# x transposed laid out by tiles in DRAM: half a tile is one piece of 8 KB for each partition instead of four of 2 KB

## The chip, the cores and the metric

The kernel runs on all 8 cores of one Trainium2 chip. Each core takes one of the 8 batch entries, with the same program and no exchange between cores. The metric is the device time in microseconds (us) of the slowest core; lower is better.

## The reference

The input x has the shape 8 x 8192 x 1024 in float32. Two layers are computed one after the other, each with a layer norm before it and one behind it:

```
x = x + layernorm(attn(layernorm(x)))
x = x + layernorm(ffn(layernorm(x)))

attn: q, k, v = x Wq, x Wk, x Wv  (16 heads of 64);  qp, kp = relu(q rw) + EPS, relu(k rw) + EPS
      kv = sum over all 8192 tokens of kp^T v;  out = (qp kv) / (qp . sum(kp) + EPS) Wo + bo
ffn:  xr, xk = mixes of x with the token before it
      out = sigmoid(xr Wr) * (relu(xk Wk)^2 Wv)
```

The sum over all tokens cuts the work in two: nothing of the attention's output can be made before k and v of the last token are done.

## The kernel before

Each core works on S = 8192 tokens. `NU` = 64 blocks of 128 tokens make `NT` = 16 tiles of `TT` = 512. The program has no scheduler: each engine's instructions stand in the order in which its function writes them, and the engines meet at semaphores.

**Start.** The weights wkT and wvT (8 chunks of 512 KB each) are loaded by SyncE's queue into `stg` (region RST), the first four blocks of x behind wkT. ScalarE sums each weight chunk (L882), VectorE centres it (L539), TensorE folds the random features into it (L226), and the two evict the folded weights.

**Stage A, by blocks of 128 tokens.** For block u TensorE makes k (`k_a`), v of block u - 3 (`v_a`) and adds to the sum over tokens (`kv_a`); all through `big` (L237). The left operand of k and v is x transposed, in bf16, of which three tiles fit: `XT[j % 3]` (regions RT0 to RT2). One tile serves four blocks. The matmuls of a tile's first block wait for its load:

```
246:                     pe.wait_ge(sem["xt%d" % (j % 3)], 32 * (j // 3 + 1))
```

x itself (not transposed, float32) comes by SyncE's queue into 8 slots of region RX; VectorE sums it (`x_sum`, L554), ScalarE sums its squares (`x_sq`, L901), and every fourth block gives four values of `rstd` (L909, L913). VectorE evicts k (`k_out`, L572, `k_max`, L580), ScalarE evicts v (`v_out`, L921). A pair of PSUM banks is given back to TensorE by the eviction three entries earlier in `PLAN`.

**The loads of x transposed.** They are issued by GpSimd, since its queue (the software one, q0) turns float32 into bf16 on the way. A tile comes in two halves of four chunks each, by `xt_load` (L1116). The tile for block u + 6 is issued behind GpSimd's addition for block u:

```
1163:                 if u % 4 == 2 and u >= 6:
1164:                     j = (u - 6) // 4
1165:                     if j + 3 < NT:
1166:                         g.wait_ge(sem["pv"], 4 * j + 4)
1167:                         xt_load(j + 3, XT[j % 3], "xt%d" % (j % 3))
```

Parts of the feed-forward weights (wvf, wr, wkf; L1181) go by the same queue.

**The stores of rstd.** After blocks 15, 31, 47 and 63 SyncE stores 16 columns of `rstd` to DRAM (`rsd`, L1282), 128 x 16 single values of 4 bytes. They are read back as a row that is the same for all partitions (`rB`, L1238). The loads of x go by the same queue (the hardware one, q1) as these stores.

**Stage B, by tiles of 512 tokens.** x transposed is loaded a second time, by the same `xt_load`, into `h1T`, scaled by GpSimd with `rB` (`h1_scale`, L1149), and multiplied with the folded q weights (L341); then come the output projection, both layer norms, and the feed-forward part (k: L475, v and r through L237).

Of the kernel before, what the change touches and what calls it, by code (L numbers as in the profile page):

```python
# [7 lines left out]
F32 = mybir.dt.float32  # L8
# [5 lines left out]
D = 1024  # L14
NCH = 8
EPS = 1e-6
LNEPS = 1e-5
TT = 512
# [26 lines left out]
def build_program(S, NT):  # L45
    nc = bass.Bass("TRN2", target_bir_lowering=False)
    NU = S // 128

    x_h = nc.dram_tensor("x", [S, D], F32, kind="ExternalInput").ap()
    xt_h = nc.dram_tensor("xt", [D, S], F32, kind="ExternalInput").ap()  # L50
    out_h = nc.dram_tensor("out", [S, D], F32, kind="ExternalOutput").ap()
    w_h = {nm: nc.dram_tensor(nm, [D, D], F32, kind="ExternalInput").ap()
           for nm in ("wqT", "wkT", "wvT", "wo", "wr", "wkf", "wvf")}
# [2 lines left out]
    bo_h = nc.dram_tensor("bo", [D], F32, kind="ExternalInput").ap()  # L56
    rsd_h = nc.dram_tensor("rsd", [S], F32).ap()
    xsv = x_h.rearrange("(n p) d -> p n d", p=128)
    xtv = xt_h.rearrange("(c p) t -> p c t", p=128)
    osv = out_h.rearrange("(n p) d -> p n d", p=128)  # L60
    rsv = rsd_h.rearrange("(n p) -> p n", p=128)

# [19 lines left out]
    with ExitStack() as ctx:  # L82
# [1016 lines left out]
        def gpsimd(g):  # L1099
# [13 lines left out]
            def xt_load(j, dst, sm):  # L1113
                for half in range(2):
                    hs = slice(4 * half, 4 * half + 4)
                    g.dma_start(dst[:, hs, :],  # L1116
                                xtv[:, hs, j * TT:(j + 1) * TT]
                                ).then_inc(sem[sm], 16)


            xt_load(0, XT[0], "xt0")
            g.memset(kac, 0.0).then_inc(sem["kz"], 1)
            g.wait_ge(sem["wst4"], 32)
            xt_load(1, XT[1], "xt1")

            g.wait_ge(sem["cen"], 16)
# [28 lines left out]
            for u in range(NU):  # L1155
                k_add(u)
                if u == 1:
                    xt_load(2, XT[2], "xt2")
# [4 lines left out]
                if u % 4 == 2 and u >= 6:  # L1163
                    j = (u - 6) // 4
# [7 lines left out]
                if 18 <= u < 54 and u % 3 == 0:  # L1172
# [3 lines left out]
                    if n == 4:  # L1176
                        g.wait_ge(sem["cen"], 32)
                    nm, dst, sm = (("wvf", WV, "wvl"), ("wr", WR, "wrl"),
                                   ("wkf", WF, "wfl"))[n // 4]
# [138 lines left out]
def _get_prog(S, NT):  # L1318
    key = (S, NT)
    if key not in _prog_cache:  # L1320
        _prog_cache[key] = build_program(S, NT)
    return _prog_cache[key]
# [38 lines left out]
```

## Time and profile before

| | |
|---|---|
| median of 3 runs | 1716.37 us (1713.07 to 1717.05) |
| the profiled execution, own time | 1713.64 us |
| its span on the slowest core (core 2) | 1711.9 us |
| spans of the 8 cores | 1700.2 to 1711.9 us |
| TensorE busy with matmuls | 1629.9 us, 95% of the span |
| VectorE, ScalarE, GpSimd busy | 59%, 55%, 20% |

A span runs from a core's first to its last instruction; the profiled execution's own time is 1.7 us above the span of its slowest core. Idle time of an engine that nobody waits for costs nothing. In the profile's counts of DMA packets the size is that of the bytes written: a piece of 2 KB of float32 that arrives as bf16 counts as 1 KB.

### The profile page before, as it was taken

The page shows a single profiled execution, that of the slowest core. Times are in us where ns is not written, and L with a number is a line of the kernel's source. Part 1 is how long each engine was busy: PE and PEld are TensorE (multiplying, and loading weights), DVE is VectorE, ACT ScalarE, POOL GpSimd, SP SyncE. Part 2 cuts the span into 40 slices and gives each one's busy share as a digit, 9 for nine tenths or more (in the row PEclk, how much of TensorE's full clock was granted, in tenths as well). Part 3 has the DMA queues.
Part 4 walks back from the last instruction along what each step waited for, and adds up shares of the span by engine and source line. Part 5 has one row for each costly group of instructions (what it writes and reads, how often), then busy time and mean ns, then how long its engine had stood idle before and what let it go on. Part 6 is the DMA issues. An engine that isn't in the chain of part 4 may idle for free.

```text
span 1711.9 us, 25242 instructions; the slowest of 8 cores (1700.2 to 1711.9 us)
## 1 busy us (share of the span) xinstructions
PE 1629.9 (95%) x7901; PEld 762.1 (45%) x8060; DVE 1018.1 (59%) x1439; ACT 935.2 (55%) x1620; POOL 338.5 (20%) x220
## 2 busy tenths in 40 slices
PE   2899999998999899999999999999999999999986
PEld 1445444443444344444444444444444444444433
DVE  4644443332324758677586776866768667686683
ACT  3545443332323557666576675756657567575553
POOL 1333443333324210110201101012010120101000
PEclk9999999998999999999999999999999999999998
DMA  9898879779651302432424324244242442423212
GB/s 251 187 261 126 179 141 127 139 113 117 147 86 32 56 7 50 130 87 67 130 50 130 99 56 132 47 129 116 43 132 44 130 126 39 128 42 123 99 26 98
DMA packets 148018, 180.74 MB, mean 106 GB/s; under 512 B 81072, under 2 KB 113840, under 8 KB 147888
## 3 DMA queue, kind: packets, MB, share of 16 engines
q1 hardware_dynamic: 110688, 138.75, 27.2%
q0 software_dynamic: 37200, 40.38, 19.7%
q8 instruction: 67, 1.10, 0.3%
q14 instruction: 63, 0.52, 0.1%
HBM read 168.58 MB, written 33.59 MB: 118 GB/s over the span
## 4 chain that ended last, share of the span: by engine, by line
PE 88%; DMA 4%; DVE 2%; issue 2%; ACT 2%; SPq 0%; DVEq 0%; POOL 0%; ACTq 0%; POOLq 0%
PE PS L237 60%; PE PS L475 12%; PE PS L341 12%; DMA RT<-xt 2%; DMA RX<-x 2%; PE PS L348 2%; PE PS L268 1%; DVE RV L788 1%; ACT junk L1011 1%; DVE RV L779 0%; ACT junk L997 0%; DVE RYF L737 0%; PE PS L410 0%; SPq L1222 0%; DVE RYF L572 0%
## 5 line engine op out<-in xcount | busy, mean ns | idle before, releaser
L475 PE MATMUL PS<-RV,RST 128*128 128x512 bf16 x1002 | 241.4, 382 | 11.6 <-DVE RV L779 8.6
L237 PE MATMUL PS<-RW,RT 128*128 128x512 bf16 x993 | 234.2, 387 | 13.8 <-DMA RT<-xt 10.4
L572 DVE SCALAR_TENSOR_TENSOR RYF<-PS,rstd,RKB 128x1024 bf16<-128x1024 f32 x64 | 82.1, 1283 | 273.2 <-PE PS L237 268.5
L237 PE MATMUL PS<-RV,RT 128*128 128x512 bf16 x1001 | 229.9, 379 | 3.2 <-DVE RV L546 2.1
L921 ACT ACTIVATE RYF<-PS,rstd 128x1024 bf16<-128x1024 f32 x64 | 71.2, 1113 | 286.0 <-PE PS L237 276.9
L237 PE MATMUL PS<-RWC,RW 128*128 128x512 bf16 x1004 | 222.6, 379 | 1.7 <-DVE RYF L737 0.7
L237 PE MATMUL PS<-RST,RV 128*128 128x512 bf16 x1004 | 222.4, 379 | 1.1
L237 PE MATMUL PS<-RWO,RT 128*128 128x512 bf16 x988 | 219.1, 379 | 1.1
L341 PE MATMUL PS<-RT,RWQ 128*128 128x512 bf16 x940 | 209.7, 379 | 1.1
L706 DVE TENSOR_TENSOR RYF<-PS,boB 128x1024 f32<-128x1024 f32 x64 | 78.4, 1225 | 214.5 <-PE PS L237 211.1
L1134 POOL TENSOR_TENSOR RKA<-RKA,RYF 128x1024 f32<-128x1024 f32 x64 | 141.9, 2217 | 290.2 <-DVE RYF L580 273.1
L1149 POOL TENSOR_TENSOR RT<-RT,rB 128x1024 bf16<-128x1024 bf16 x60 | 126.6, 2134 | 328.8 <-DVE RYF L759 275.9
L1116 POOL DMA_DIRECT2D RT<-xt x62 | 47.8, 772 | 581.4 <-PE PS L341 538.1
L475 PEld LDWEIGHTS PS<-RV,RST 128*128 128x128 bf16 x1024 | 100.6, 98 | 133.4 <-issue 15.2
L237 PEld LDWEIGHTS PS<-RWC,RW 128*128 128x128 bf16 x1024 | 100.1, 98 | 121.7 <-issue 1.1
L237 PEld LDWEIGHTS PS<-RV,RT 128*128 128x128 bf16 x1024 | 99.9, 98 | 121.9 <-issue 2.0
L237 PEld LDWEIGHTS PS<-RST,RV 128*128 128x128 bf16 x1024 | 100.2, 98 | 120.8
L237 PEld LDWEIGHTS PS<-RW,RT 128*128 128x128 bf16 x1024 | 98.9, 99 | 123.7 <-issue 21.5
L237 PEld LDWEIGHTS PS<-RWO,RT 128*128 128x128 bf16 x1008 | 98.6, 98 | 119.0
L341 PEld LDWEIGHTS PS<-RT,RWQ 128*128 128x128 bf16 x960 | 93.8, 98 | 112.6
L1090 ACT ACTIVATE RW<-PS 128x1024 bf16<-128x1024 f32 x64 | 65.5, 1023 | 138.9 <-PE PS L237 138.9
L797 DVE TENSOR_SCALAR RW<-PS 128x512 bf16<-128x512 f32 x128 | 88.3, 691 | 74.7 <-PE PS L475 73.2
(115 smaller groups left out, 1914.2 us busy)
## 6 DMA issues: line engine op xcount, KB each, us to landing
RX<-x SPq DMA_DIRECT2D x128, 512.0 KB, 8.5
out<-RYF SPq DMA_DIRECT2D x64, 512.0 KB, 6.4
RT<-xt POOLq DMA_DIRECT2D x62, 512.0 KB, 10.4
RST<-wkT SPq DMA_DIRECT2D x8, 512.0 KB, 15.4
RST<-wvT SPq DMA_DIRECT2D x8, 512.0 KB, 24.5
RST<-wqT SPq DMA_DIRECT2D x8, 512.0 KB, 28.0
RST<-wo SPq DMA_DIRECT2D x8, 512.0 KB, 20.7
rB<-rsd SPq DMA_DIRECT2D x16, 256.0 KB, 3.4
```

What stands on the lines that cost most here:

```text
L237: ins = pe.matmul(p[:, half * 512:(half + 1) * 512], lhs(kd), rhs(kd, half), start=(kd == 0), stop=(kd == NCH - 1))
L341: ins = pe.matmul(bank(b), WQ[:, kd, c * 128:(c + 1) * 128], (h1T1 if i == 1 else h1T)[:, kd, :], start=(kd == 0), stop=(kd == NCH - 1))
L348: pe.matmul(bank(b), ksbd[:, c, :], qn[:, c, :], start=True, stop=True).then_inc(sem["pn"], 1)
L475: ins = pe.matmul(bank(b), WF[:, kd, c * 128:(c + 1) * 128], xk[:, kd, :], start=(kd == 0), stop=(kd == NCH - 1))
L572: v.scalar_tensor_tensor(KP[:, u % KPR, :], pair(pair_no("K", u)), rstd[:, u:u + 1], bkB[:, :], OP.mult, OP.add).then_inc(sem["kst"], 1)
L706: v.tensor_tensor(YF[:, s % 2, :], pair(s % 2), boB[:, :], OP.add).then_inc(sem["ye"], 1)
L797: v.tensor_scalar(kact[:, c, :], bank(4 + (2 * c + 2) % 3), 0.0, None, OP.max).then_inc(sem["kr"], 1)
L921: sc.activation(VV[:, u % VR, :], pair(pair_no("V", u)), AF.Copy, scale=rstd[:, u:u + 1]).then_inc(sem["vev"], 1)
L1090: sc.activation(rr[:, s, :], pair(s % 2), AF.Sigmoid).then_inc(sem["sg"], 1)
L1116: g.dma_start(dst[:, hs, :], xtv[:, hs, j * TT:(j + 1) * TT]).then_inc(sem[sm], 16)
L1134: g.tensor_tensor(kac, kac, KP[:, u % KPR, :], OP.add).then_inc(sem["kacc"], 1)
L1149: g.tensor_tensor(buf[:, sl, :], buf[:, sl, :], rB[:, :].unsqueeze(1).broadcast_to([128, 2, TT]), OP.mult).then_inc(sem["h1s"], 1)
```

## The change

The host lays x transposed out by tiles: the array is [tile, partition, chunk x token] instead of [feature, token]. A partition's share of half a tile, 4 chunks of 512 tokens, is then one contiguous piece of 2048 float32 values (8 KB) in DRAM, where it was four pieces of 512 values (2 KB), 4 MB apart. `xt_load` describes source and target as 128 x 2048 instead of 128 x 4 x 512. The target in SBUF was contiguous before and is filled with the same values at the same places. The number, place and order of the instructions of every engine, and the bytes that are moved, stay as they are. Both uses of `xt_load` (stage A and stage B) change.

```diff
-    xt_h = nc.dram_tensor("xt", [D, S], F32, kind="ExternalInput").ap()
+    xt_h = nc.dram_tensor("xt", [S // TT, 128, NCH * TT], F32,
+                          kind="ExternalInput").ap()
...
-    xtv = xt_h.rearrange("(c p) t -> p c t", p=128)
...
             def xt_load(j, dst, sm):
                 for half in range(2):
                     hs = slice(4 * half, 4 * half + 4)
-                    g.dma_start(dst[:, hs, :],
-                                xtv[:, hs, j * TT:(j + 1) * TT]
+                    g.dma_start(dst[:, hs, :].rearrange("p c t -> p (c t)"),
+                                xt_h[j, :, 2048 * half:2048 * half + 2048]
                                 ).then_inc(sem[sm], 16)
...
-        m["xt"] = np.ascontiguousarray(np.asarray(xin[b], np.float32).T)
+        m["xt"] = np.ascontiguousarray(
+            np.asarray(xin[b], np.float32).reshape(NT, TT, NCH, 128)
+            .transpose(0, 3, 2, 1).reshape(NT, 128, NCH * TT))
```

## Rows read from the trace of the kernel before

**Rows 1.** The page of the slowest core: span, engines, DMA queues, chain.

```profile
span 1711.9 us, 25242 instructions; the slowest of 8 cores (1700.2 to 1711.9 us)
...
DMA packets 148018, 180.74 MB, mean 106 GB/s; under 512 B 81072, under 2 KB 113840, under 8 KB 147888
...
q0 software_dynamic: 37200, 40.38, 19.7%
...
PE 88%; DMA 4%; DVE 2%; issue 2%; ACT 2%; SPq 0%; DVEq 0%; POOL 0%; ACTq 0%; POOLq 0%
```

**Rows 2.** The chain of core 2 in order of time: start us, us, what.

```profile
9.46 31.47 DMA RX<-x
...
366.79 41.16 DMA RT<-xt
```

**Rows 3.** Spans and granted clocks of the cores.

```profile
core 0: 1700.2 us, clock 0.994
core 1: 1709.2 us, clock 0.989
core 2: 1711.9 us, clock 0.989
core 3: 1700.7 us, clock 0.993
core 4: 1702.5 us, clock 0.992
core 5: 1709.6 us, clock 0.990
```

**Rows 4.** Waits of TensorE on core 2, 45 to 530 us: total, times, longest.

```profile
PE PS L237 <- DMA RT<-xt: 6.7, 1, 6.7
PE PS L226 <- DVE RWC L539: 3.9, 2, 3.5
```

**Rows 5.** The same view of core 1, 360 to 440 us.

```profile
PE PS L237 <- DMA RT<-xt: 3.8, 1, 3.8
```

**Rows 6.** The same view of core 5, 360 to 440 us.

```profile
PE PS L237 <- DMA RT<-xt: 4.6, 1, 4.6
```

**Rows 7.** VectorE's timeline, core 2, 397 to 423 us: start, us, instruction, idle before.

```profile
397.76 1.28 DVE L572 SCALAR_TENSOR_TENSOR RYF<-PS,rstd,RKB 128x1024 bf16<-128x1024 f32 x1 [1.00 <-ACT rstd L913]
...
414.72 1.28 DVE L572 SCALAR_TENSOR_TENSOR RYF<-PS,rstd,RKB 128x1024 bf16<-128x1024 f32 x1 [14.15 <-PE PS L237]
...
422.08 1.28 DVE L572 SCALAR_TENSOR_TENSOR RYF<-PS,rstd,RKB 128x1024 bf16<-128x1024 f32 x1 [4.55 <-PE PS L237]
```

**Rows 8.** TensorE's timeline, core 2: the last matmuls before the stall.

```profile
400.74 0.61 PE L268 MATMUL PS<-RYF 128*128 128x128 bf16 x8
```

**Rows 9.** SyncE's timeline around the third store of rstd.

```profile
366.65 0.33 SPq L1232 DMA_DIRECT2D RX<-x  x1
367.34 0.38 SPq L1282 DMA_DIRECT2D rsd<-rstd  x1
374.01 30.99 SPq L1232 DMA_DIRECT2D RX<-x  x1
```

**Rows 10.** DMA issued 367.3 to 376 us: KB each, us to landing.

```profile
RX<-x SPq DMA_DIRECT2D x1, 512.0 KB, 51.7
rsd<-rstd SPq DMA_DIRECT2D x1, 8.0 KB, 56.3
```

**Rows 11.** DMA queues, 386 to 396 us: packets, MB, share of 16 engines.

```profile
q0 software_dynamic: 175, 0.24, 90.1%
q1 hardware_dynamic: 431, 0.00, 3.7%
```

**Rows 12.** DMA queues, 20 to 30 us.

```profile
q1 hardware_dynamic: 660, 2.41, 70.6%
q0 software_dynamic: 391, 0.38, 30.4%
```

**Rows 13.** DMA queues, 3 to 32.6 us.

```profile
q1 hardware_dynamic: 2003, 6.68, 70.9%
q0 software_dynamic: 984, 0.98, 29.2%
```

**Rows 14.** Waits of TensorE on core 2, 30 to 45 us.

```profile
PE PS L237 <- DMA RT<-xt: 3.7, 1, 3.7
```

**Rows 15.** Busy TensorE by stretches, core 2: us, busy, clock, DMA share, GB/s.

```profile
600.00:1600.00 1000.00, 994.35 (x4535) 1.00 0.34 87
```

## Prediction

> **What bounds the kernel now.** I read the page first. The chain that ended last is 88% TensorE and 4% DMA [rows 1]: an edit that touches only transfers can win what lies in those 4%, and no more unless a transfer hides behind another. The chain in order of time has just two long DMA pieces. One is a load of x at the start, 31.47 us from 9.46; the other is a load of x transposed that was issued at 366.79 and landed 41.16 us later, at 407.95 [rows 2]. The windows by stretch show the rest closed: from 600 to 1600 us TensorE is busy 994.35 us of 1000, with the DMA engines at 0.34 [rows 15], so in stage B a faster load of x transposed meets nobody who waits. What is to be won lies before 600 us.
>
> Next the cores. Core 2 takes 1711.9 us, cores 1 and 5 take 1709.2 and 1709.6, but cores 0, 3 and 4 only 1700.2 to 1702.5 with the same program [rows 3]. The waits of TensorE show why: on core 2 it waits 6.7 us for x transposed in stage A, on cores 1 and 5 3.8 and 4.6 us [rows 4 to 6]; the same view of cores 0, 3 and 4 has no such row in that stretch. The stall costs more than it lasts. VectorE evicts k once per block, and two evictions stand 422.08 - 414.72 = 7.36 us apart behind the stall, but 414.72 - 397.76 = 16.96 us across it [rows 7]. So one stall takes 16.96 - 7.36 = 9.6 us: 6.7 of waiting, and 2.9 in which TensorE works at a lower granted clock after its rest. That is just about core 2's distance to core 4 (9.4).
>
> Why is this one load late? At 367.34, half a microsecond behind it, SyncE issues the third store of rstd, 2048 single values on queue q1, which takes 56.3 us to land; the load of x behind it takes 51.7 us, and its issue alone holds SyncE for 30.99 us [rows 9, 10]. From 386 to 396 us the two queues get 431 packets of the store and 175 of q0 through, while q0's packets are in flight for 90.1% of all engine time: 0.901 x 160 / 175 = 0.82 us each [rows 11]. The same kind of packet takes 0.304 x 160 / 391 = 0.124 us at 20 to 30 us [rows 12]. So a packet of x transposed costs a turn between slow packets of the store, and there are 64 of them on each engine for a tile (2 halves x 128 partitions x 4 pieces / 16 engines).
>
> **The change part by part.** (a) Packets. The 64 half loads (32 tiles: 16 in stage A, 16 in stage B) lose 384 packets each: q0 falls from 37200 to 37200 - 24576 = 12624 [rows 1]. The issues on GpSimd stay 64.
>
> (b) Engine time of a tile. No piece of 8 KB exists in the trace; bounds come from its neighbours. 2 KB pieces take 124 ns; q1's pieces (nearly all 4 KB, 3.65 KB in the mean) take 0.706 x 160 / 660 = 171 ns [rows 12]. An 8 KB piece takes no less than 171 ns, and, if cost went with bytes alone, 4 x 124 = 496 ns. The line through the two points has (171 - 124) / 1.65 = 28 ns per KB and gives 171 + 4.35 x 28 = 293 ns, which I take because both points are measured in the same crowded stretch. A tile then costs an engine 16 x 293 = 4.7 us instead of 64 x 124 = 7.9: 3.2 us less, between 0 (bytes alone) and 5.2 (171 ns).
>
> (c) The start. From 3 to 32.6 us the queues fill 70.9 + 29.2% of the engines [rows 13], so engine time is what the chain's load of x waits for. q0 has passed 984 of the tile's packets by then, 61 of 64 an engine. With the change the tile's 16 packets pass early and weights and x follow; before the last chunk of wkT an engine spends 4.7 us on the tile instead of 61 x 0.124 = 7.6. The whole start moves forward by 2.9 us, between 0 and 4.9 (16 x 0.171 = 2.7). TensorE's own wait of 3.7 us there [rows 14] goes, but it lies beside the chain through x, so it is not added. First chunks of wkT come later, since a turn of q0 now takes 8 KB; the last one decides.
>
> (d) The stall at 401 us. TensorE was ready at 401.3 (its last matmul starts at 400.74 and lasts 0.61) [rows 8], 34.6 us after the issue; the load took 41.2. It need only be 16% quicker. With a quarter of the turns, landing is between 41.2 / 4 = 10.3 us and, if bytes decide, 41.2 again. I take turns, by the 0.82 us a packet above: 16 turns at about 0.64 us (41.2 / 64) plus 0.17 for the longer piece is some 13 us. The stall and its 2.9 us of clock go whole: 9.6 on core 2, and by the same working 3.8 + 2.9 on core 1 and 4.6 + 2.9 on core 5, which brings these to 1702.3, 1702.5 and 1702.1. The slowest core is then 4 or 1 at 1702.5: 9.4 us less than now.
>
> The Trainium skill, "DMA: Bandwidth & Descriptors", section "Queues, rings and completion order", says that each DMA engine takes turns between its queues a whole packet at a time. By that rule fewer packets are fewer turns behind the store, and the trace agrees so far as rows 11 show packets that cost 0.82 us where they cost 0.124 elsewhere.
>
> (e) What is late next. With the stall gone, VectorE wants x of block 56 at its eviction of k 50, 397.76 + 3 x 7.36 = 419.8, plus 1.2 us: 421.0. Before, that load was issued at 374.01 and landed at 425.7 [rows 9, 10], 4.7 us too late. VectorE idles 4.55 us per block [rows 7], so even then nearly all is absorbed before TensorE's pair is wanted. And the queue in front of it drains faster: q0 has 160 packets per engine at hand in these 50 us (two tiles, two weight parts), and 64 afterwards. I cost it at nothing; without that cover it is a few tenths.
>
> (f) Stage B: nothing, by TensorE's 994 of 1000 us.
>
> **The sum.** On the slowest core of the profiled execution: 9.4 + 2.9 = 12.3 us, 1711.9 to 1699.6; its own time 1713.64 to 1701.3. The median of the runs shown is 2.7 us above the profiled execution, which gives 1704.
>
> **The rivals.** *Bytes decide, or the hardware cuts the pieces up.* Then neither term moves and the time is 1716. The long packet times of rows 11 can as well be a memory kept busy by single-value writes, which would slow 8 KB in proportion. Against it: two pieces of different size in rows 12 don't cost in proportion to bytes (171 ns for 3.65 KB, 124 for 2).
> The Trainium skill speaks for this rival in "DMA: Bandwidth & Descriptors", section "Specifications": transfers reach line rate from 512 B, which pieces of 2 KB had passed already. By that the sum would be zero.
>
> *Only the start wins.* Bytes decide beside the store, turns elsewhere: the tile's 3.2 us make the stall 3.5 instead of 6.7, as clock and stall still cost; 1716 - 2.9 - 3.2 = 1710.
>
> *Long pieces push others back (slower).* While a tile is in flight q0 puts 8 KB against q1's 4 KB in a turn. A load of x or a weight that shares its turns is 16 x (0.293 - 0.124) = 2.7 us later. It decides where a load has less than that in hand, plus the 4.55 us that VectorE idles: block 56 above, if its landing moves from 425.7 to 428.4. Then x_sum is 7.4 us late, VectorE 2.8 us, TensorE about 1 to 3 us; and if the stall stayed beside it, the time would be 1719 or, with the clock's 2.9 us again, 1722. Against it: cores 0, 3 and 4 run without stall and show no wait for x.
>
> **How the numbers follow.** Forecast (stall and start both win) 0.64, its own range 1698 to 1709; only the start 0.12; no change 0.18; slower 0.06. The low end has both terms at their best, and the 2.7 us by which the median lies above the profiled execution as part of the stall: 1716.4 - 9.6 - 4.9 - 2.7 = 1699, and 2 us, half the scatter of the runs shown, below it. The high end reaches into "no change". Runs of this kernel can tell 0.3% (5 us) from nothing: below 1711.2 is faster. Forecast whole and most of "only the start" lie there: 0.73 faster; 0.21 same; 0.06 slower.
>
> **What would show it.** Packets of q0 12624 and those under 2 KB 113840 - 32768 = 81072. The load of the tile at 366 us lands in under 20 us; no wait for x transposed between 360 and 440 us on any core; cores within 4 us of each other. At the start the chain's x lands near 38 instead of 40.9. Wrong if the packets don't fall, if the landing stays near 40, or if VectorE waits for x around 420.

## Result and the profile after

The changed kernel takes 1701.46 us, median of 4 runs (1699.86 to 1706.26), against 1716.71 (1713.07 to 1717.51) for the kernel before on the same chip: a ratio of 0.9918, 95% interval 0.9896 to 0.994. The forecast was 1704 us, with 1698 to 1709 for the case in which start and stall both win. The time came out close. An execution can fall into a slower state, in which the cores of a die show a lower granted clock, and all medians and ratios here are of the executions outside it. Both places where time was to be won, the start and the stall near 400 us, gave their share. But the reason that the prediction gave, fewer and larger pieces, is not what made the gain in time: pieces of the old size at other places in DRAM give the same, as the experiments show.

The page of the changed kernel (core 5, its slowest), the lines that answer to [rows 1]:

```profile
span 1700.8 us, 25401 instructions; the slowest of 8 cores (1693.3 to 1700.8 us)
...
DMA packets 123442, 180.74 MB, mean 106 GB/s; under 512 B 81072, under 2 KB 81072, under 8 KB 123312
...
q0 software_dynamic: 12624, 40.38, 16.5%
...
PE 92%; DVE 2%; ACT 2%; issue 2%; DMA 1%; DVEq 0%; SPq 0%; ACTq 0%
```

q0's packets fell to 12624 and those under 2 KB to 81072, both exactly as worked out. TensorE's share of the chain rose from 88% to 92%, and DMA's fell from 4% to 1%. What is left of DMA in the chain is no longer a load of x or of x transposed: in the chain in order of time (start us, us, what) it is a chunk of wkT at the start.

```profile
5.30 18.27 DMA RST<-wkT
```

The stall is gone. VectorE's evictions of k on core 5, which answer to [rows 7] (start us, us, instruction, idle before), keep their step of 7.35 us across the block that had waited:

```profile
392.54 1.28 DVE L573 SCALAR_TENSOR_TENSOR RYF<-PS,rstd,RKB 128x1024 bf16<-128x1024 f32 x1 [1.00 <-ACT rstd L914]
399.89 1.28 DVE L573 SCALAR_TENSOR_TENSOR RYF<-PS,rstd,RKB 128x1024 bf16<-128x1024 f32 x1 [4.55 <-PE PS L238]
407.24 1.28 DVE L573 SCALAR_TENSOR_TENSOR RYF<-PS,rstd,RKB 128x1024 bf16<-128x1024 f32 x1 [4.55 <-PE PS L238]
```

No core has a wait of TensorE for x transposed between 45 and 530 us any more. The start is shorter too. The line of the eviction of k tells it: the first of its 64 instructions starts at 43.6 us on core 2, where before it was 50.7, and the last at 508.1 instead of 525.0. First the changed kernel, then the kernel before (durations of one in ns, then the first and last start in us):

```profile
L573 DVE SCALAR_TENSOR_TENSOR RYF<-PS,rstd,RKB x64: 1277/1284/1285, 43.6 to 508.1; 128x1024 bf16<-128x1024 f32 x64
```

```profile
L572 DVE SCALAR_TENSOR_TENSOR RYF<-PS,rstd,RKB x64: 1266/1284/1285, 50.7 to 525.0; 128x1024 bf16<-128x1024 f32 x64
```

So on core 2 the start gives 7.1 us and the stretch from first to last eviction (474.3 us before, 464.5 after) gives 9.8. The turn between the stages gives 1.6 more: the first y_out (L707, before L706) follows the last eviction of k by 42.5 us, before by 44.1. That step is either 42.4 to 42.5 or about 44 us, by core, in both kernels, and where it is 44 TensorE's clock falls to its lower level (1.2 GHz) for a moment just there: the granted clock of core 2 was 0.89 from 560 to 575 us before, and 1.00 from 545 to 555 us after, where core 0, with 44.1, had 0.83. As both kernels have cores of either kind, these 1.6 us are not counted for the layout. Together that is 18.5 of the 18.6 us by which core 2's span fell (1711.9 to 1693.3).

The slowest core gained less, since part of it was lost again in stage B:

```profile
core 2: 1693.3 us, clock 0.993
core 3: 1693.3 us, clock 0.993
core 4: 1700.7 us, clock 0.988
core 5: 1700.8 us, clock 0.988
```

Core 5 took from 552.6 to 1623.4 us, 1070.8 us, from its first y_out to its last, and core 2 from 550.6 to 1616.0, 1065.4 us: the 5.4 us lie in stage B, where core 5's granted clock was 0.99 from 600 to 1600 us and core 2's 1.00. In the kernel before core 2 took 1065.6 us for the same stretch, so stage B gave nothing. In the profile of the same kernel on another chip (below) all cores lie between 1692.8 and 1695.9 us.

**Half of the engines trailed.** One reading that the prediction had not made carries the rest. A load raises its semaphore 16 times, as many as there are DMA engines, and the trace holds these times; they are read here as one for each engine that is through with its share. For the last chunk of wkT on core 2, in us:

```
before  19.8 20.1 20.2 20.2 20.5 20.6 21.6 22.5 25.4 28.2 28.5 28.8 29.9 30.1 31.1 32.4   mean 25.0
after   24.8 25.1 25.2 25.2 25.3 25.4 25.4 25.4 25.4 25.4 25.5 25.5 25.7 25.7 26.1 26.2   mean 25.5
```

Before, eight engines were through by 22.5 us and the last at 32.4. After, all are through within 1.4 us. A wait ends with the last of the 16, and here that last one came 6.2 us sooner, while the mean did not move forward: the tile's two halves now pass ahead of this chunk (they landed at 25.4 and 39.6 us before, and at 16.1 and 21.2 after).

The chain of the kernel before ran through the third load of x. Its completions on core 2:

```
before  25.5 25.8 25.8 25.9 26.2 26.4 26.6 28.3 32.2 37.6 37.9 37.9 39.8 39.8 40.3 40.9   mean 32.3
after   29.3 29.5 29.6 29.7 29.7 29.8 29.9 29.9 29.9 29.9 30.0 30.0 30.1 30.2 30.2 30.4   mean 29.9
```

Here the mean did move, by 2.4 us, and the last by 10.5. The engine time of the tile matches the mean. From 3 to 45 us on core 2 (packets, MB, share of 16 engines), first before, then after:

```profile
q0 software_dynamic: 1056, 1.05, 23.2%
```

```profile
q0 software_dynamic: 295, 1.08, 16.2%
```

That is 9.7 us of each engine's time before and 6.8 after, 2.9 less. The rest of the 10.5 us is the evening out of the engines. The means over 16 engines on which the prediction built ([rows 12, 13]) cannot show it. Of the 10.5 us the first eviction of k moved by 7.1, since the chain now runs through wkT.

### The profile page after: what moved, and what is told of

Same layout as the page of the kernel before. It is cut to its first block, busy times and chain, and to the rows that moved or that the text cites. A ratio compares the mean times of both kernels' runs of the same rounds, so it can differ in the third digit from the quotient of the medians.

```text
span 1700.8 us, 25401 instructions; the slowest of 8 cores (1693.3 to 1700.8 us)
## 1 busy us (share of the span) xinstructions
PE 1641.5 (97%) x8060; PEld 762.8 (45%) x8060; DVE 1015.8 (60%) x1439; ACT 935.4 (55%) x1620; POOL 326.0 (19%) x220
## 2 busy tenths in 40 slices
DMA packets 123442, 180.74 MB, mean 106 GB/s; under 512 B 81072, under 2 KB 81072, under 8 KB 123312
## 3 DMA queue, kind: packets, MB, share of 16 engines
q0 software_dynamic: 12624, 40.38, 16.5%
## 4 chain that ended last, share of the span: by engine, by line
PE 92%; DVE 2%; ACT 2%; issue 2%; DMA 1%; DVEq 0%; SPq 0%; ACTq 0%
PE PS L238 63%; PE PS L476 12%; PE PS L342 12%; PE PS L269 2%; PE PS L349 2%; DMA RST<-wkT 1%; DVE RV L789 1%; ACT junk L1012 1%; DVE RV L780 0%; ACT junk L998 0%; DVE RYF L738 0%; PE PS L227 0%; DVE RYF L573 0%; ACT junk L902 0%; PE PS L411 0%
## 5 line engine op out<-in xcount | busy, mean ns | idle before, releaser
L238 PE MATMUL PS<-RWO,RT 128*128 128x512 bf16 x1008 | 225.5, 385 | 0.0
L707 DVE TENSOR_TENSOR RYF<-PS,boB 128x1024 f32<-128x1024 f32 x64 | 78.4, 1225 | 218.6 <-PE PS L238 216.8
L1117 POOL DMA_DIRECT2D RT<-xt x62 | 34.9, 565 | 577.3 <-PE PS L342 541.9
## 6 DMA issues: line engine op xcount, KB each, us to landing
RST<-wvT SPq DMA_DIRECT2D x8, 512.0 KB, 17.2
RST<-wo SPq DMA_DIRECT2D x8, 512.0 KB, 12.9
```

What stands on the lines that cost most here:

```text
L238: ins = pe.matmul(p[:, half * 512:(half + 1) * 512], lhs(kd), rhs(kd, half), start=(kd == 0), stop=(kd == NCH - 1))
L707: v.tensor_tensor(YF[:, s % 2, :], pair(s % 2), boB[:, :], OP.add).then_inc(sem["ye"], 1)
L1117: g.dma_start(dst[:, hs, :].rearrange("p c t -> p (c t)"), xt_h[j, :, 2048 * half:2048 * half + 2048]).then_inc(sem[sm], 16)
```

## The experiments

Each is timed against the kernel before on its own chip, whose median was 1711.70 us for tiled_2k, pad_4k, first_8k and rest_a_8k, 1718.92 for chunk_pad, pad_256, cheap_store and tiled_8k_pad, and 1711.03 for the three in the second table. So ratios are what compares. The changed kernel and pad_4k, each timed on two chips, differ by 0.0007 and 0.0013 in their ratios. "Completions" are those of the eighth wkT chunk on core 2, first to last of 16; "first k" is the first eviction of k on core 2; "late load" is the time from issue to landing of the second half of the tile that is loaded near 366 us, lowest to highest of the eight cores, and core 2's, in one execution of each kernel.

| kernel | pieces, step between them | us | ratio, 95% interval | completions | first k | late load | core 2 |
|---|---|---|---|---|---|---|---|
| before | 2 KB, 4 MB | 1716.71 | | 19.8 to 32.4 | 50.7 | 26.2 to 41.2 | 41.2 |
| changed | 8 KB | 1701.46 | 0.9918, 0.9896 to 0.994 | 24.8 to 26.2 | 43.6 | 10.3 to 17.7 | 12.9 |
| tiled_2k | 2 KB, 4 KB | 1698.73 | 0.9918, 0.9896 to 0.994 | 20.2 to 26.9 | 44.2 | 18.0 to 32.4 | 23.3 |
| pad_4k | 2 KB, 4.5 MB | 1696.50 | 0.9903, 0.9878 to 0.9929 | 21.2 to 24.7 | 42.0 | 15.2 to 29.3 | 19.1 |
| chunk_pad | 2 KB, 4 MB + 4 KB | 1699.97 | 0.9894, 0.9879 to 0.991 | 22.5 to 26.7 | 43.9 | 15.0 to 28.5 | 20.2 |
| pad_256 | 2 KB, 4 MB + 32 KB | 1709.59 | 0.9951, 0.9935 to 0.9968 | 19.8 to 29.2 | 46.7 | 20.5 to 38.7 | 25.7 |
| first_8k | tile 0: 8 KB | 1701.36 | 0.9935, 0.9916 to 0.9955 | 23.8 to 25.3 | 43.0 | 21.1 to 36.4 | 21.1 |
| rest_a_8k | tiles 1 to 15: 8 KB | 1704.37 | 0.995, 0.9931 to 0.997 | 20.4 to 30.9 | 50.6 | 10.2 to 21.1 | 17.2 |
| cheap_store | 2 KB, 4 MB | 1705.95 | 0.9927, 0.9912 to 0.9943 | 21.1 to 31.7 | 52.2 | 14.1 to 17.2 | 16.4 |
| tiled_8k_pad | 8 KB | 1698.06 | 0.988, 0.9865 to 0.9896 | 23.9 to 27.1 | 45.3 | 10.5 to 18.0 | 18.0 |

The late load scatters widely over the cores, and core 2 of the kernel before is its slowest, so a comparison of core 2 alone says too much there.

**Pieces or places: tiles in DRAM, but pieces of 2 KB.**

```diff
+    xtv = xt_h.rearrange("j p (k h t) -> j p k h t", k=4, h=2)
...
-                    g.dma_start(dst[:, hs, :].rearrange("p c t -> p (c t)"),
-                                xt_h[j, :, 2048 * half:2048 * half + 2048]
+                    g.dma_start(dst[:, hs, :],
+                                xtv[j, :, :, half, :]
...
-            .transpose(0, 3, 2, 1).reshape(NT, 128, NCH * TT))
+            np.asarray(xin[b], np.float32).reshape(NT, TT, 2, 4, 128)
+            .transpose(0, 4, 3, 2, 1).reshape(NT, 128, NCH * TT))
```

> x transposed by tiles in DRAM as after the change, but with the 8 chunks of a partition in the order 0 4 1 5 2 6 3 7, so that half a tile is again four pieces of 2 KB, now 4 KB apart instead of 4 MB. Packets as before (37200 on q0). If the number of pieces (turns) made the gain: all of it goes back, 1714 to 1717 us, first eviction of k at 50 to 51 us, a stall near 400 us. If it was the place of the rows in DRAM (32 KB and 4 MB apart, on which half of the DMA engines trailed in the kernel before): as after the change, 1699 to 1704 us, first eviction near 44 us, and all 16 completions of the eighth wkT chunk within some 2 us, where before they spread over 12.6 us.

Measured: 0.9918, the very ratio of the whole change, with q0's packets as before:

```profile
q0 software_dynamic: 37200, 40.38, 20.2%
```

The number of pieces is not what made the gain. Two effects of it remain, with the step of 4 MB gone from both. The late load lands after 18.0 to 32.4 us where the changed kernel has 10.3 to 17.7; TensorE asks for it only some 34 us after its issue, so this costs nothing. And on seven cores TensorE waits 0.2 to 2.2 us for x transposed near 69 us, where the changed kernel doesn't wait. The completions of wkT are spread over 6.7 us on core 2, half of what they were. The evictions, TensorE's waits for x transposed from 45 to 530 us and the late load's landing (min, median, max of its two halves), core 0:

```profile
L574 DVE SCALAR_TENSOR_TENSOR RYF<-PS,rstd,RKB x64: 1278/1284/1285, 44.1 to 510.7; 128x1024 bf16<-128x1024 f32 x64
PE PS L239 <- DMA RT<-xt: 2.1, 1, 2.1
DMA to landing us min/median/max: 17.1/24.6/32.1
```

**Only the rows' places: 4 KB more to each row.**

```diff
-    xt_h = nc.dram_tensor("xt", [D, S], F32, kind="ExternalInput").ap()
+    xt_h = nc.dram_tensor("xt", [D, S + 1024], F32, kind="ExternalInput").ap()
```

> The layout of before, but each row of x transposed is 4 KB longer in DRAM (36 KB from one feature to the next instead of 32 KB). Pieces of 2 KB, 4.5 MB apart. Turns: as before, 1714 to 1717 us, first eviction of k at 50 to 51 us. Place in DRAM by the power of two: as after the change or nearly, 1699 to 1706 us, engines in step. A locality of another kind (one open region for a whole tile) would give as before here and as after in the run with 2 KB pieces by tiles.

Measured: 0.9903, all of the gain in time, with the shape of every DMA as it was. Core 2:

```profile
L572 DVE SCALAR_TENSOR_TENSOR RYF<-PS,rstd,RKB x64: 1266/1284/1286, 42.0 to 506.1; 128x1024 bf16<-128x1024 f32 x64
DMA to landing us min/median/max: 7.8/13.5/19.1
```

A load of x transposed has two steps in DRAM that are powers of two: 32 KB from partition to partition and 4 MB from a partition's piece to its next. The row's padding changes both. The next kernel changes one.

**Only the step between a partition's pieces.**

```diff
-    xt_h = nc.dram_tensor("xt", [D, S], F32, kind="ExternalInput").ap()
+    xt_h = nc.dram_tensor("xt", [NCH, 128 * S + 1024], F32, kind="ExternalInput").ap()
...
-    xtv = xt_h.rearrange("(c p) t -> p c t", p=128)
+    xtv = xt_h[:, 0:128 * S].rearrange("c (p t) -> p c t", p=128)
```

> The layout of before, pieces of 2 KB, features 32 KB apart as before, but each block of 128 features (a chunk) is followed by 4 KB of padding: the four pieces of a partition are 4 MB + 4 KB apart instead of 4 MB. If the 4 MB between a partition's pieces made half of the engines trail: as with padded rows, 1696 to 1700 us, completions of the eighth wkT chunk within 4 us. If it is the 32 KB from partition to partition: as before, 1711 to 1717 us, completions spread over 10 us or more, first eviction of k at 50 to 51 us. Turns: as before too.

Measured: 0.9894; the partitions still lie 32 KB apart. Core 2:

```profile
L572 DVE SCALAR_TENSOR_TENSOR RYF<-PS,rstd,RKB x64: 1278/1284/1285, 43.9 to 511.0; 128x1024 bf16<-128x1024 f32 x64
DMA to landing us min/median/max: 10.7/15.5/20.2
```

So at the start it is the exact 4 MB between the four pieces of a partition. The start is 1.9 us longer than with padded rows (42.0), the completions are spread over 4.2 us instead of 3.5, and cores 0 to 7 wait 0.8 to 3.5 us for x transposed near 69 us, where with padded rows only core 1 waits (1.0): some of the cost may hang on the 32 KB, too.

**How much padding.** In `pad_256` the row is `S + 64` elements long.

> Rows padded by 256 bytes only (32 KB + 256 B from feature to feature). Place, if any break of the power of two is enough: 1696 to 1700 us as with 4 KB. Place, if the step has to reach another region of DRAM of some KB: as before or in between, 1704 to 1717 us.

Measured: 0.9951, about half of the gain. The cores fall apart: the first k of core 2 stands at 46.7 us, that of core 1 at 49.6, and core 1 stalls, as cores 3, 4 and 6 do (1.4 to 4.3 us). First the eviction on core 1, then TensorE's wait from 360 to 440 us, then the late load's landing:

```profile
L572 DVE SCALAR_TENSOR_TENSOR RYF<-PS,rstd,RKB x64: 1278/1284/1285, 49.6 to 521.0; 128x1024 bf16<-128x1024 f32 x64
PE PS L237 <- DMA RT<-xt: 3.3, 1, 3.3
DMA to landing us min/median/max: 15.5/26.6/37.7
```

With 256 bytes a row, chunks lie 4 MB + 32 KB apart. Why this step helps half and the smaller one, 4 MB + 4 KB, wholly is open. The two kernels differ in the partitions' step too, 32 KB + 256 B against 32 KB, and that may matter.

The Trainium skill, "DMA: Bandwidth & Descriptors", section "Latency and other measured facts", reports the same kind of thing for copies between DRAM tensors: a row pitch of 4 MiB at half the rate of 512 KiB, cured by 4 KB of padding and not by 192 B, with channels of the memory that coincide as an inference. The step there is the one from partition to partition. The runs here agree as to the 4 KB, for loads into SBUF with 4 MB between the pieces of a partition (0.9894). No run here has the 192 B: 256 B for each row put 32 KB between the chunks, and helped half (0.9951). No run here shows what goes on in the memory.

**The start alone, the rest of stage A alone.** The change is applied to tile 0 of stage A alone, from a second input in the new layout, and in the other kernel (condition `0 < len(calls) < 16`, the number of the call) to tiles 1 to 15 of stage A alone.

```diff
+                    if j == 0 and sm == "xt0":
+                        g.dma_start(dst[:, hs, :].rearrange(
+                            "p c t -> p (c t)"),
+                            xn_h[j, :, 2048 * half:2048 * half + 2048]
+                            ).then_inc(sem[sm], 16)
+                        continue
```

> Only the very first load of x transposed (tile 0 in stage A) comes in pieces of 8 KB; all others as before. From the traces of before and after, the first eviction of k moves from 50.7 to about 44 us on every core, and the stall near 400 us stays on some cores: 7 us off the time, 1709 to 1711 us. By the prediction's own start term (2.9 us) it would be 1713 to 1714.

> Tile 0 as before, tiles 1 to 15 of stage A in pieces of 8 KB, stage B as before. The start stays (first eviction of k at 50 to 51 us), the stall near 400 us goes: 1706 to 1709 us. If stage B had a part in the gain, this and the run with the first tile alone would add up to less than the whole change's 15 us.

Measured: 0.9935 (10.3 us in the medians, of this chip's 1711.70) and 0.995 (7.3 us). With the first tile alone the first k stands at 43.0 to 45.0 us on all cores, so the start's term is some 7 us and not 2.9. It gave more than those 7, and more than was expected: the stall was expected to stay and was short on three cores (0.4 to 2.0 us) and gone on the others. The worst core, 4, waits 2.0 us for a load that lands after 36.4 us:

```profile
L574 DVE SCALAR_TENSOR_TENSOR RYF<-PS,rstd,RKB x64: 1278/1284/1285, 44.8 to 513.4; 128x1024 bf16<-128x1024 f32 x64
PE PS L239 <- DMA RT<-xt: 2.0, 1, 2.0
DMA to landing us min/median/max: 18.8/27.6/36.4
```

So an earlier start alone brings the late load from 26.2 to 41.2 us down to 21.1 to 36.4, in the old layout and with the old store. Why, with load and store issued as close together as before, wasn't found. With the rest of stage A alone the first k is where it was, and no core stalls:

```profile
L574 DVE SCALAR_TENSOR_TENSOR RYF<-PS,rstd,RKB x64: 1276/1284/1286, 50.6 to 515.7; 128x1024 bf16<-128x1024 f32 x64
```

The two add up to 17.6 us, more than the whole (some 14 us by the ratio 0.9918), as they overlap in the stall.

**The store beside the late load.**

```diff
-    rsv = rsd_h.rearrange("(n p) -> p n", p=128)
+    rsc = rsd_h.rearrange("(g p n) -> g p n", g=4, p=128)
...
-                    sy.dma_start(rsv[:, sl], rstd[:, sl],
-                                 allow_slow_non_contiguous=True
+                    sy.dma_start(rsc[gi, :, :], rstd[:, sl]
```

> The layout of before throughout; the four stores of rstd put a partition's 16 values side by side (128 pieces of 64 bytes instead of 2048 of 4 bytes). The row read back is then in a wrong order, so stage B scales with the wrong token's values; this part of the computation is changed. If the store made the load near 366 us late: it lands in under 35 us, no wait near 400 us, the start stays at 50 to 51 us, 1703 to 1707 us. If the placement alone did it: the stall stays, 1711 to 1717 us.

In this kernel the row that is read back is in another order, so stage B scales with the values of other tokens. Measured: 0.9927, and the start didn't move forward (first k at 52.2 us on core 2). The late load, in the old layout, lands after 16.4 us, and no core stalls. The landing views of the load and of the store, near 366 us on core 2; first the kernel before, then this one:

```profile
DMA to landing us min/median/max: 20.0/30.6/41.2
DMA to landing us min/median/max: 56.3/56.3/56.3
```

```profile
DMA to landing us min/median/max: 11.1/13.7/16.4
DMA to landing us min/median/max: 9.5/9.5/9.5
```

So the stall needs two things at once, and with the start unmoved taking away either removes it: the 2048 single values of the store (here), and the old layout of the load beside it (tiles 1 to 15 in pieces of 8 KB, above). That second kernel changes size and place together. The three with new places and pieces of 2 KB have next to no stall either (0.3 us on one core of tiled_2k), but their start moved too, which alone takes most of it away. How much of the stall is due to the place, how much to the size and how much to the earlier start was not separated; a kernel with tile 0 in the old layout and tiles 1 to 15 in padded rows would do it.

**Both, and the order at the start.** `tiled_8k_pad` is the changed kernel with 4 KB of padding behind a partition's 16 KB of a tile.

> The changed layout (pieces of 8 KB) with 4 KB of padding behind each partition's 16 KB of a tile, 20 KB from partition to partition. Place: 16 KB is a power of two still, and if it costs anything, this is 1 to 4 us below the changed kernel, 1695 to 1698 us. Turns: the same as the changed kernel, 1699 to 1702 us.

Measured: 0.988, beside a reference of 1718.92. In microseconds it is 1698.06, between the two ranges that were expected. The changed kernel didn't run on this chip, so whether the padding gives it anything is open. Its start is that of the changed kernel (first k at 43.8 to 45.3 us on the cores): the step of 16 KB costs nothing that shows there.

In the changed kernel the tile's large pieces all pass ahead of wkT, whose eighth chunk then lands at 26.2 us; TensorE can't use the tile before wkT is folded. So one kernel, tiled_8k_pad with one wait more, holds it back:

```diff
+            g.wait_ge(sem["wst3"], 16)
             xt_load(0, XT[0], "xt0")
```

> Pieces of 8 KB with 4 KB of padding behind each partition's 16 KB, and GpSimd waits for the fourth chunk of wkT before it issues the first tile. If the tile's place ahead of wkT is what costs the changed kernel 2 us of start against the padded rows, the eighth chunk of wkT lands 2 to 3 us sooner than 26.0, the first eviction of k stands at 41 to 43 us, and the time is that of the padded rows or up to 1 us less. If the tile then lands after TensorE is ready (about 30 us), the start is as in the changed kernel or later.

> The layout of before with rows 4 KB longer, pieces of 2 KB, once more, beside the changed kernel on one chip. In its first run the first eviction of k stood at 42.0 us where the changed kernel has 43.6 to 44.4, since 64 small pieces hold up wkT less than 16 large ones that all go ahead. If that start carries through, it is 1 to 3 us below the changed kernel; if pieces of 8 KB are worth something of their own, it is above it.

> The changed kernel as it is, for comparison on this chip: 0.990 to 0.993 of the kernel before.

| kernel | us | ratio, 95% interval | cores, first k |
|---|---|---|---|
| changed_again | 1697.56 | 0.9925, 0.9912 to 0.9938 | 43.0 to 44.0 |
| pad_4k_again | 1695.84 | 0.9916, 0.9903 to 0.9929 | 41.6 to 42.4 |
| held_8k | 1694.64 | 0.9906, 0.9894 to 0.9919 | 39.6 to 40.8 |

The eighth chunk of wkT lands at 21.1 us on core 2, 5.1 sooner than in the changed kernel (2 to 3 were expected), and the start is 3 us shorter. TensorE then waits 4.0 to 5.8 us for the tile on all eight cores. The loads of x behind it now end the start: the chain's DMA on core 1, the slowest, is again RX<-x. The 1.7 us by which pad_4k_again lies below changed_again agree with its expectation, 1 to 3 us. Of the three held_8k has the lowest median, and all its executions (up to 1695.02 us) lie below those of the changed kernel (from 1695.59), though the intervals of the ratios overlap. It has the padding besides the wait, so the time is of both. Its evictions on core 2:

```profile
L573 DVE SCALAR_TENSOR_TENSOR RYF<-PS,rstd,RKB x64: 1279/1284/1286, 40.8 to 504.6; 128x1024 bf16<-128x1024 f32 x64
```

## Why the prediction was right, and where it was not

**What bounds the kernel: right.** Two places, start and stall, and nothing in stage B. The start alone and the rest of stage A alone showed the two, and stage B took 1065.6 us on core 2 before and 1065.4 after.

**(a) Packets: right**, 12624 and 81072.

**(b) Engine time of a tile: right in size.** Forecast 3.2 us less for each engine; measured 2.9 less on q0 from 3 to 45 us. Padded rows with pieces of 2 KB bring 2.1 of it (18.2% of the engines), so even of this the larger part is not the number of pieces.

**(c) The start: mis-sized, since the wait was taken to follow the mean engine.** The term was 2.9 us, at most 4.9; measured 7.1 on core 2, and 6.2 to 7.4 on the others. The mean engine was indeed through with the chain's load of x 2.4 us sooner. But the load is in with the last engine, and it landed at 30.4 us instead of 40.9, where about 38 was forecast. What was gained beyond the term is the lag of eight engines, which came from pieces exactly 4 MB apart: pieces of 2 KB at other places give the same start (44.2, 43.9 and 42.0 us).

**(d) The stall: size and place right, mechanism half right.** It went whole, worth 9.8 us on core 2 where 9.6 was forecast. The 2.9 us of it that were put to the clock are borne out: in the kernel before core 2's granted clock was 0.53 from 403 to 414 us, mostly its lower level (1.2 GHz), after TensorE had stood still from 401.3 on. The load lands after 12.9 us, forecast 13. That the store's single values hold it up is shown by the cheap store. Fewer turns were forecast to make the load quick, and the size of the pieces does that: 10.3 to 17.7 us against 18.0 to 32.4 in pieces of 2 KB in the same region of DRAM. But so much was not needed. TensorE asked for the tile 34.6 us after its issue, and with all 64 pieces an engine the load is in by then in all three kernels with new places. That 12.9 met the forecast of 13 is partly luck, as the cores lie between 10.3 and 17.7.

**(e) What is late next: right.** VectorE has no wait for x near 400 us; the load of x issued behind the store lands after 26.0 us on core 2 where it had taken 51.7.

**The sum.** Forecast 12.3 us for the slowest core, measured 1711.9 - 1700.8 = 11.1: the start gave 4 more and the lower granted clock of cores 4 to 7 took 5.4 in stage B. The closeness of that single number is partly luck; in the medians it is 15.3 us against 12.3. Core 7, which the prediction's rows leave out, took 1704.5 us before, with a stall of 3.3; that changes nothing in the sum. Cores within 4 us of each other was wrong in this execution (7.5), and right on the next chip.

**The rivals.** That bytes decide and nothing changes did not come. The rule of the Trainium skill named there, full rate from 512 B on, is borne out in the time: from 2 KB to 8 KB, without the step of 4 MB, the ratio is 0.9918 both times. The landing of the late load, 18.0 to 32.4 us against 10.3 to 17.7, does not follow it. The time fell nevertheless, because the edit changed the places as well, which no rival had. Longer pieces that push others back: at the start they do, by some 3 us that the held tile wins back, but this is less than the layout gives.

## What to carry to other kernels

When a layout edit changes both the size and the place of a transfer's pieces, separate them before believing in size: pad the old layout by 4 KB, which is one line of the kernel and one of the host's, and see whether the gain comes. Here it came whole. Read a load's 16 completions and not the mean of the DMA engines: a wait ends with the last, and a spread of 12 us between first and last was here the sign of a step in DRAM that cost time. Compare all cores before believing one core's landing. A stall can need two causes at once, here a store of single values and a slow load; look at what else was issued within a microsecond of the late transfer, and try the cheaper of the two cures.

## What the runs showed of the hardware

- With x transposed in rows of 32 KB and pieces 4 MB apart, eight of the 16 DMA engines were through with the same chunk 3 to 13 us behind the others (19.8 to 22.5 against 25.4 to 32.4 us). 4 KB of padding for each chunk leaves 4.2 us of spread, 4 KB for each row 3.5.
- The transfers of wkT, in another queue and contiguous, are late with them (32.4 us before, 24.7 with padded rows), and so are the loads of x (40.9 before, 30.8).
- A store of 2048 values of 4 bytes took 56.3 us on core 2 beside this load and 30.6 in the kernel with padded rows; of 128 pieces of 64 bytes, 9.5.
- Beside that store, half a tile laid out by tiles in DRAM landed after 18.0 to 32.4 us in pieces of 2 KB and after 10.3 to 17.7 in pieces of 8 KB.
- GpSimd's issue of a half tile costs 768 ns described as 128 x 4 x 512 and 550 ns as 128 x 2048 (median). It does not show in the time: tiled_2k has 761 ns near 361 us and the same ratio, and GpSimd is busy 19% of the span. In the changed kernel:

```profile
L1117 POOL DMA_DIRECT2D RT<-xt x62: 528/550/856, 3.7 to 1509.6; - x62
```
